# Gate layer of a graph network on one Trainium2 core: a pair's transposes issued together, and the scatter of three pairs ago placed among the fp32r products

## The diff under test

TensorE's order in a pair changes. The four transposes of a pair are issued together, and only then does TensorE wait for the attributes and issue the four fp32r products into p_hid; the accumulation group is now one for the whole bank. The scatter goes from the end of the pair to the place between the gate products and the product with W2, and it is that of three pairs ago, not two. VectorE adds the scatter of four pairs ago, not three, and the ring of one-hots has 6 places, not 4. The work is the same, and so is the order in which VectorE and ScalarE do theirs.

```diff
@@ -1652,10 +1652,11 @@
     with ctx:
         def tmp(name, shape, dt=FP32):
             return ctx.enter_context(nc.sbuf_tensor(name, shape, dt))
+        HOTS = 6
         rows = tmp("l3_rows", [P, R, G, 2 * D])
         attr = tmp("l3_attr", [P, R, G, P])
         stack = tmp("l3_stack", [P, 2, G, P], FP32R)
-        hot = tmp("l3_hot", [P, R, G, P], FP32R)
+        hot = tmp("l3_hot", [P, HOTS, G, P], FP32R)
         hidT = tmp("l3_hidT", [P, 2, DC, G, P])
         gsum = tmp("l3_gsum", [P, 2, G, D])
         gate = tmp("l3_gate", [P, 2, G, D])
@@ -1756,7 +1757,7 @@
             @block.vector
             def _(dve):
                 V = nc.vector
-                there = Windows(k, dve, 3)
+                there = Windows(k, dve, 4)
 
                 def stack_low(u, j):
                     dve.wait_ge(stack_high, u + 1)
@@ -1782,41 +1783,42 @@
                     if reached(u, 2):
                         split_low(u - 2, (j - 2) % GRING)
 
-                    one_hots(nc, k, u, j % R, hot, hot_ready)
+                    one_hots(nc, k, u, j % HOTS, hot, hot_ready)
                     dve.wait_ge(gate_made, u + 1)
                     wait(dve, gate_in, u - 1)
                     V.tensor_tensor(gsum[:, b, :, :], p_gate[b][:, :, :], rows[:, j % R, :, D:2 * D], ALU.add).then_inc(gsum_in, 1)
                     if reached(u, 1):
                         message(u - 1, 1 - b)
-                    if reached(u, 3):
-                        accumulate(nc, k, dve, u - 3, there(u, j), seg[1 - b], D, summed, added)
+                    if reached(u, 4):
+                        accumulate(nc, k, dve, u - 4, there(u, j), seg[b], D, summed, added)
                 message(NG - 1, (NG - 1) % 2)
                 split_low(NG - 2, NG - 2)
                 split_low(NG - 1, NG - 1)
                 for s in range(NG, STEPS):
-                    one_hots(nc, k, s, s % R, hot, hot_ready)
-                    accumulate(nc, k, dve, s - 3, there(s, 0), seg[(s - 3) % 2], D, summed, added)
-                for s in range(STEPS - 3, STEPS):
-                    accumulate(nc, k, dve, s, there(s + 3, 0), seg[s % 2], D, summed, added)
+                    one_hots(nc, k, s, s % HOTS, hot, hot_ready)
+                    accumulate(nc, k, dve, s - 4, there(s, 0), seg[s % 2], D, summed, added)
+                for s in range(STEPS - 4, STEPS):
+                    accumulate(nc, k, dve, s, there(s + 4, 0), seg[s % 2], D, summed, added)
 
             @block.tensor
             def _(pe):
                 mm = nc.tensor.matmul
 
-                chosen = Slots(k, pe, 2)
+                chosen = Slots(k, pe, 3)
 
                 def hidden(u, i, j):
 
                     b = j % 2
                     pe.wait_ge(gathered[j % R], turn(i, j) * 16 * G + 16 * G)
-                    pe.wait_ge(stacked, u + 1)
                     wait(pe, hid_in, u - 1)
                     for c in range(DC):
-                        f = slice(c * P, (c + 1) * P)
                         for e in range(G):
-                            mm(p_hid[b][:, c, e * P:(e + 1) * P], rows[:, j % R, e, f], k.ident[:, :], is_transpose=True, start=(e == 0), stop=False)
+                            mm(p_hid[b][:, c, e * P:(e + 1) * P], rows[:, j % R, e, c * P:(c + 1) * P], k.ident[:, :], is_transpose=True,
+                               start=(c == 0 and e == 0), stop=False)
+                    pe.wait_ge(stacked, u + 1)
+                    for c in range(DC):
                         for part in (w_high, w_low):
-                            last = mm(p_hid[b][:, c, :], part[:, f], stack[:, b, :, :], start=False, stop=(part is w_low))
+                            last = mm(p_hid[b][:, c, :], part[:, c * P:(c + 1) * P], stack[:, b, :, :], start=False, stop=(c == DC - 1 and part is w_low))
                     last.then_inc(hid_made, 1)
 
                 def gates(u, j):
@@ -1845,20 +1847,20 @@
                     wait(pe, added, s - 1)
                     for e in range(G):
                         for n, part in enumerate((high, low)):
-                            last = mm(seg[b][:, 0:D], hot[:, j % R, e, :], part[:, bass.DynSlice(slot, 1), e, :].rearrange("p o f -> p (o f)"),
+                            last = mm(seg[b][:, 0:D], hot[:, j % HOTS, e, :], part[:, bass.DynSlice(slot, 1), e, :].rearrange("p o f -> p (o f)"),
                                       start=(e == 0 and n == 0), stop=(e == G - 1 and n == 1))
                     last.then_inc(summed, 1)
 
                 for u, i, j in pairs(pe, slots=GRING):
                     hidden(u, i, j)
                     gates(u, j)
+                    if reached(u, 3):
+                        segment(u - 3, (j - 3) % GRING, chosen(u, j))
                     if reached(u, 1):
                         times_w2(u - 1, (j - 1) % 2)
-                    if reached(u, 2):
-                        segment(u - 2, (j - 2) % GRING, chosen(u, j))
                 times_w2(NG - 1, (NG - 1) % 2)
-                for s in range(NG - 2, STEPS):
-                    segment(s, s, chosen(s + 2, 0))
+                for s in range(NG - 3, STEPS):
+                    segment(s, s, chosen(s + 3, 0))
 
 
 def nodes_gate(nc, k, sb, ps, sem):
```

## What the kernel has to compute

```python
src, dst = (edge_index[0], edge_index[1])
ei = jnp.concatenate([x[src], edge_attr], axis=-1)      # 256 + 64 features
core = jnp.maximum(ei @ W1 + b1, 0.0) @ W2 + b2
gate = jax.nn.sigmoid(ei @ Wg + bg)
msg = gate * core
agg = jax.ops.segment_sum(msg, dst, num_segments=x.shape[0])
out = agg + x
...
```

## Baseline

| what | value |
|---|---|
| time, median of three runs | 4299.01 us (4291.82 to 4301.18) |
| profiled execution: its time, its span | 4295.35 us, 4293.6 us |
| mean granted TensorE clock | 0.954 |
| TensorE busy over the span | 3708.7 us (86%) |
| VectorE busy over the span | 2947.9 us (69%) |
| ScalarE busy over the span | 1715.7 us (40%) |
| 3600 to 3800 us, inside the gate stage: TensorE, VectorE, ScalarE, GpSimd busy | 197.14, 159.22, 109.76, 97.54 us |
| the same stretch: granted clock, share of the DMA engines | 1.00, 0.59 |
| 3400 to 3800 us: pairs whose scatter was run | 102 |

### One profiled run, no edit

One profiled execution on the slowest core, in us unless ns is written; L12 is line 12 of the kernel. 1 busy time (PEld: TensorE's weight loads), 2 busy tenths in 40 slices (PEclk: granted clock), 3 DMA queues, 4 the chain that ended last, 5 costly groups with the idle time before them and its releaser, 6 DMA issues. The chain is left out here.

```text
span 4293.6 us, 99514 instructions
## 1 busy us (share of the span) xinstructions
PE 3708.7 (86%) x19291; PEld 3129.0 (73%) x19292; DVE 2947.9 (69%) x9830; ACT 1715.7 (40%) x5153; POOL 2489.4 (58%) x2661
## 2 busy tenths in 40 slices
PE   8989999889999999785777777755999999999995
PEld 7777777777777777664566566633999998999994
DVE  5444444566666666876777777776877777778787
ACT  1111111122111112773555555555555555555552
POOL 7777777357777776005777777702444444444442
PEclk9999999999999999896999999977999999999996
DMA  8888877357777776004333333402665555555551
GB/s 252 259 250 246 244 236 233 98 158 236 233 233 233 231 231 185 1 8 99 106 106 106 106 106 106 105 9 91 172 169 167 169 168 166 166 169 168 168 168 52
DMA packets 435728, 687.93 MB, mean 160 GB/s; under 512 B 73040, under 2 KB 331307, under 8 KB 435499
## 3 DMA queue, kind: packets, MB, share of 16 engines
q0 software_dynamic: 142432, 416.79, 35.7%
q1 hardware_dynamic: 247995, 227.86, 17.1%
q10 hardware_dynamic: 45072, 41.05, 2.8%
HBM read 631.33 MB, written 54.08 MB: 160 GB/s over the span
## 5 line engine op out<-in xcount | busy, mean ns | idle before, releaser
L268 POOL DMA_INDIRECT l_rows<-p_table,l_idx x626 | 597.7, 955 | 635.4 <-ACT l_idx L255 534.6
L268 POOL DMA_INDIRECT l_rows<-x_table,l_idx x672 | 636.8, 948 | 271.2 <-issue 172.7
L268 POOL DMA_INDIRECT l_rows<-h_table,l_idx x626 | 603.1, 963 | 204.5 <-issue 159.0
L275 DVE TENSOR_SCALAR l_hot<-iota,rel_t 128x128 f32<-128x128 f32 (+1 forms) x2672 | 677.5, 304 | 51.9 <-issue 44.5
L268 POOL DMA_INDIRECT l_rows<-in_x,l_idx x626 | 593.6, 948 | 194.6 <-issue 189.4
L283 DVE TENSOR_TENSOR agg<-agg,l_seg 128x257 f32 (+1 forms) x1332 | 555.9, 417 | 189.7 <-issue 132.8
L1836 PE MATMUL l_p_core<-w,l_hidT 128*128 128x256 f32 x2504 | 591.0, 379 | 0.0
L1307 PE MATMUL l_seg<-l_rows,l_hot 128*128 128x257 f32 x1344 | 389.5, 416 | 203.3 <-DVE agg L283 184.1
L1836 PEld LDWEIGHTS l_p_core<-w,l_hidT 128*128 128x128 f32 x2504 | 474.5, 189 | 62.6
L536 PE MATMUL l_prod<-we,l_attr 128*128 128x256 f32 x1878 | 461.6, 382 | 4.6 <-issue 4.6
L825 PE MATMUL l_prod<-we,l_attr 128*128 128x256 f32 x1878 | 458.2, 380 | 0.0
(11 more groups left out here) (332 smaller groups left out, 7622.0 us busy)
## 6 DMA issues: line engine op xcount, KB each, us to landing
l_attr<-in_ea SPq DMA_DIRECT2D x626, 192.0 KB, 3.6
e_table<-l_made ACTq DMA_DIRECT2D x313, 128.0 KB
l_made<-e_table SPq DMA_DIRECT2D x313, 128.0 KB
l_attr<-in_ea SPq DMA_DIRECT2D x626, 64.0 KB
l_rows<-x_table,l_idx POOLq DMA_INDIRECT x672, 2.8
l_rows<-in_x,l_idx POOLq DMA_INDIRECT x626, 3.9
l_rows<-h_table,l_idx POOLq DMA_INDIRECT x626
l_rows<-p_table,l_idx POOLq DMA_INDIRECT x626
```

What stands on the lines that cost most here:

```text
L268: nc.gpsimd.indirect_dma_start(rows[:, j, e, :], None, table, bass.IndirectOffsetOnAxis(idx[:, j, e:e + 1], 0)).then_inc(gathered[j], 16)
L275: last = nc.vector.tensor_scalar(hot[:, j, e, :], k.iota[:, :], col(k.rel_t, s * G + e), None, ALU.is_equal)
```

## Measured

Change in run time: +3.6%.

The changed kernel takes 4454.56 us (4439.93 to 4460.76, 4 runs), against 4300.1 us of the kernel before in the same comparison: a ratio of 1.0356, 95% interval 1.0339 to 1.0374. It is slower by about 155 us, where a gain of 9 us had been forecast.

The account below looks back on a forecast made before the run. Gate stage bound at nearly one rate by TensorE's gapless stream (3.81 us a pair) and the VectorE-ScalarE ring (about 3.80 us); about 5 us from fewer switches plus 4 us at turns, together 9 us, gave 4290 us, between 4268 and 4306.

Parts of the forecast that it names:

- a gain of 9 us: Whole kernel: about 5 us over 313 pairs plus 4 us in 13 turns of the loop, giving 4290 us.
- the engines only shift phase: Gate stage: later W2 products delay VectorE's message by about 0.47 us, but nothing on TensorE needs it sooner.
- The way to the other side: TensorE, short fp32r products: the scatter's register work and waits open a 0.1 us gap, 4315 us; slower had chance 0.18.
- 0.3 us a turn: Turn of the loop: TensorE's 1.30 us scatter wait should go with the scatter a pair older; 4 us in 13 turns.
- VectorE's delay: Turn of the loop: VectorE comes 2.92 us late, 2.2 us more than usual, and those 2.2 us stay.
- their fewer switches: TensorE's pair: two of three switches from transposes to fp32r products and back go, 0.03 us; 0.01 to 0.02 get through.
- neither term: The gain's two parts: fewer transpose switches, about 5 us over 313 pairs, and the loop's turn, 4 us in 13 turns.
- the order of VectorE and ScalarE closes by itself: Gate stage: from gsum through sigmoid, stack and one-hots back to gsum takes about 3.80 us, its order unchanged.

## Afterwards

### Why the prediction was wrong

**The main cause.** The forecast was 4290 us, and the changed kernel took 4454.56 us. The change closed a ring through TensorE and VectorE that had been open. TensorE issues the scatter ahead of the product with W2. VectorE's message waits for that product, its add of a finished scatter stands behind the message in its fixed order, and with only two buffers for the sums the next scatter but one waits for that add. With the add moved to four pairs ago, the add that a scatter needs is the one made moments before it: product with W2, message, add, scatter, product with W2. A turn of this ring took 4.20 us (0.04 + 0.61 + 0.41 + 0.43 + 2.71), where a pair had taken 3.81. Over the whole stage the median pair went from 3.83 to 4.21 us; these 0.38 us, over the 312 steps from one pair to the next, are 119 us of the 155. With nothing but the add put back to three pairs ago, one lag in VectorE's program, the kernel took 4285.44 us against 4299.85 us before: with the ring open nothing of the loss is left.

**The step that failed.** The prediction said that the product with W2 ends about 0.47 us later against TensorE's start of a pair, that this delays the message, and that nothing on TensorE needs the message sooner, so the engines only shift phase. It asked who needs the message and left out what stands behind it on VectorE. The add there was checked against no reader, though the diff moved both ends of that wait: the scatter earlier in the pair, the add one scatter later. In the kernel before, an add started 0.61 us after the message and the scatter that needed it came at the end of TensorE's next pair, 2.38 us after the add's end; in the changed kernel it came 0.43 us after it.

**The way to the other side.** The prediction named register work and waits of the scatter, no longer hidden under the long product, as the strongest risk, at 0.1 us a pair and 4315 us. An idle time of 0.3 us did appear at that place, and the profile even calls it "issue", but it is another thing: with the add a pair earlier the same register work and waits stand there and the scatter's matmul follows the last gate product after 0.12 us, with no gap. The profile's releaser misled at the turn too, where it named ScalarE; the distance of 0.43 us from the end of the add, the same in steady pairs, in late pairs and at the turn, names the true one.

**The turn of the loop.** The forecast was that TensorE's wait of 1.30 us there would go and 0.3 us a turn be won. Instead VectorE's late start, which had reached TensorE only in part, came through the ring: 3.14 us of wait, during which the granted clock fell to 0.50, and one W2 product took 3.62 instead of 1.89 us. Part of that wait is new on VectorE itself: with the add four pairs behind, it stands idle a second time at each turn, ahead of the one-hots, for 1.09 to 2.38 us (1.24 at this turn). With the add at three pairs it does not, and the prediction, which kept VectorE's delay as it was, had no such term. Three pairs around that turn took 18.4 us (from the start of gsum, VectorE's sum for the gate, at 3409.42 to the one at 3427.81) against 3 x 4.20 = 12.6, a cost of 5.8 us; in the kernel before the pair at the turn took 6.01 us against 3.81, a cost of 2.2 us. The stage has eleven such turns, where the prediction counted 13. Over all eleven, three pairs each, the cost was 54.3 us in the changed kernel and 24.5 us in the kernel before, each against its own median pair. These 30 us and the 119 us of the steady pairs are 149 of the 152.6 us by which the stage grew. The add is also 0.30 us late twice in a turn of 24 pairs, and the ring hands that on: the message-to-message pitch there was 4.58 us; other pairs took only 4.1 us, and the two nearly cancel. Of the clock's share one part can be read: at nine of the eleven turns a W2 product took 2.73 to 3.62 us, together 12.1 us more than nine at 1.89. How much of the rest of the 30 us is the clock's and how much VectorE's second idle time was not separated.

**What held.** That the transposes together are harmless held: done alone they gave 4293.27 us, a ratio of 0.9991 (0.9979 to 1.0004). The forecast had put 0.03 us of TensorE's pair on their fewer switches, with no row behind it; from a pair's first transpose to its first gate product it was 0.92 us before and 0.91 us after (medians, 3400 to 3800 us). The forecast gain of 9 us has the size of what the new order on TensorE gives once the ring is open, with only the add put back to three pairs ago: 14 us, a ratio of 0.9975 (0.9965 to 0.9985), with the gate stage 12 us shorter (from 1224.4 to 1212.3 us). That the sizes are near is in part luck, since neither term came out as forecast. At the turn almost nothing came back: gsum to gsum across it took 5.96 us against 6.01. The gain is in the steady pair, 3.79 us against 3.83 as medians over the stage, and what gave it is not shown. The forecast also held that the order of VectorE and ScalarE closes by itself in about 3.80 us. The pair of 3.79 us shows that this ring is no longer than that; it does not show that the ring sets the pace, for TensorE streamed without a gap there and may have set it.

**Both halves are needed for the loss.** With the scatter back behind the W2 product, and the lags of three and four pairs kept, the kernel took 4294.41 us; with the new place and lags but the old transposes it took 4455.3 us.

### What to carry to other kernels

When an operation moves on one engine, list for each wait of that operation the instruction that ends it, and what stands ahead of that instruction on its own engine; then walk on until the chain ends or comes back to its start, and add up the durations on the way. A lag that is made greater on the consumer of a double buffer makes the producer wait later: producer and consumer lags have to be looked at together. Where the profile says "issue" for a gap that repeats, look for an instruction on another engine whose end stands at a constant distance ahead of it.

### What the runs showed of the hardware that was not expected

From the end of VectorE's add to the scatter's weight load, whose operand addresses come from registers, there were 0.43 us in most pairs (0.33 to 0.51 in nearly all others), ten times the 0.04 us from the modelled end of the W2 product to the message. How much of it is the semaphore and how much the register work behind the wait was not measured. With no wait pending, that register work cost TensorE nothing, even among fp32r products 0.12 us apart. In the kernel before, TensorE's waits of 1.09 to 1.77 us at the eleven turns left the granted clock at 1.00. In the changed kernel they were 2.89 to 4.29 us long. At nine turns the clock fell to 0.50, in the wait of 3.14 us before its end and behind the wait of 2.89 us just after it; waits of 3.01 and 2.99 us left it at 1.00, so the length of the wait alone does not tell. With the add four pairs behind, VectorE stood idle a second time at each turn of the loop, 1.24 us at the one shown; with three pairs it did not, and the cause is open.
